# Two transformer layers on eight cores: a rounding operation to ScalarE, a product to GpSimd, and re-ordered copies

## The diff under test

The unit that rounding to FP4 uses was made by VectorE from the exponent bits of the divided value. For the weights ScalarE now writes `abs(x) * (2^22 - 8)` into a buffer that the transposed weights use later, and VectorE keeps the two rounding operations; activations and hidden values round as before. In a unit `u`, ScalarE copies the up half from PSUM into `h_raw` behind the tanh, VectorE makes the activation alone, and GpSimd multiplies in place in `h_raw`. The two banks are then given back when the activation is made and when the copy is done, and no longer with the product. The row copies are two list entries, the first for the rounded parts and the second for the other two passes. In layer 0's scores the masks are added after all heads of the step. The bias rows' load is a step of its own, later in ScalarE's list. The lists of all engines are ordered anew.

```diff
+        def round_by(link, xn, unit_of):
+            link(v.scalar_tensor_tensor(xn, unit_of, ROUND_C, xn, ALU.max, ALU.add))
+            return v.scalar_tensor_tensor(xn, unit_of, ROUND_C, xn, ALU.max, ALU.subtract)
...
@@ sync
-                    for n, (of_q, of_k) in enumerate(PASSES):
+                    for n in (1, 2) if step in begun else (0,):
+                        of_q, of_k = PASSES[n]
...
@@ orders, SP
-negmax.0.0 negmax.0.1 rows.1.0 rows.1.1 negmax.0.2 rows.1.2 negmax.0.3 negmax.1.0 negmax.1.1 rows.1.3
+negmax.0.0 negmax.0.1 rows.1.0 rows.1.0 rows.1.1 rows.1.1 negmax.0.2 negmax.0.3 negmax.1.0 rows.1.2 rows.1.2 rows.1.3 rows.1.3
...
@@ gpsimd
+                elif kind == "u":
+                    pool.wait_ge(*at("act_ready", step))
+                    pool.tensor_tensor(h_part(h_raw, n), f_tanh[n % 2], h_part(h_raw, n), ALU.mult).then_inc(sems["h_ready"], 1)
...
@@ tensor, scores of layer 0 (the same for the transposed scores)
-                            if m % per_bank == per_bank - 1:
-                                last = pe.matmul(cols[:, m + 1 - per_bank:m + 1, n - P:n], identb[:, :], repeated(mask_q, per_bank), ...
+                    if a == 0:
+                        for m in range(0, len(heads), per_bank):
+                            last = pe.matmul(cols[:, m:m + per_bank, n - P:n], identb[:, :], repeated(mask_q, per_bank), ...
...
@@ tensor, u
-                    bank_reader[banks] = [at("h_ready", step)] * 2
+                    bank_reader[banks] = [at("act_ready", step), at("tanh_ready", step)]
...
@@ scalar
-                    if i == 0:
-                        act.dma_start(biases[:, :], d["biases"]).then_inc(prep_small, 16)
...
-                    act.activation(f_tanh[w], ps[:, s, 0:HALVES[w][1]], ACT.Tanh, scale=0.5).then_inc(sems["tanh_ready"], 1)
+                    act.wait_ge(*at("hq_ready", ("hq", i - 1, step[2], 3)))
+                    act.activation(f_tanh[w], ps[:, s, 0:wide], ACT.Tanh, scale=0.5)
+                    copy(h_part(h_raw, step[2]), ps[:, s + 1, 0:wide]).then_inc(sems["tanh_ready"], 1)
+                elif kind == "biases":
+                    act.dma_start(biases[:, :], d["biases"]).then_inc(sems["biases_in"], 16)
+                elif kind == "wq":
+                    act.wait_ge(*at("wq2", ("wq", i, 1)))
+                    act.wait_ge(*at("wt_lo", ("wt", i - 2, 1)))
+                    act.activation(wt_raw[i % 2][:, 0:w.shape[-1]], w, ACT.Abs, scale=ABS_SCALE).then_inc(sems["wq_unit"], 1)
...
@@ vector
-                    ch.link(stt(half, half, 1.0, ps[:, s, 0:wide], ALU.add, ALU.mult))
-                    dve.wait_ge(*at("hq_ready", ("hq", i - 1, n, 3)))
-                    tt(h_part(h_raw, n), half, ps[:, s + 1, 0:wide], ALU.mult).then_inc(sems["h_ready"], 1)
+                    stt(half, half, 1.0, ps[:, s, 0:wide], ALU.add, ALU.mult).then_inc(sems["act_ready"], 1)
...
-                    quant_round(ch.link, w).then_inc(sems["wq3"], 1)
+                    round_by(ch.link, w, wt_raw[i % 2][:, 0:w.shape[-1]]).then_inc(sems["wq3"], 1)
```

More of the change, by code:

```diff
@@ L39 @@
 ROUND_C = 1.5 * 2.0**22
+ABS_SCALE = 2.0**22 - 8
 TIE_DOWN = 1.0 - 2.0**-22
@@ L131 @@
     "PE": """
[L132 to L156, removed]
+warm.10@0 tp.0.0@7 warm.1@0 tp.0.1@4 warm.13@0 qk.0.0@3 qk.0.1@0 warm.15@1 v.0@2 max.0.0.0@3 max.0.0.1@0 tp.1.0@5
@@ new lines @@
+tp.1.1@2 warm.4@6 negmax.0.0@3 wt.0.0@6 wt.0.1@5 max.0.1.0@0 max.0.1.1@1 qk.1.0@4 negmax.0.1@6 max.0.2.0@3
+max.0.2.1@0 exp.0.0.0@6 exp.0.0.1@5 warm.1@2 negmax.0.2@4 max.0.3.0@3 max.0.3.1@6 pv.0.0.0@2 pv.0.0.1 warm.2@0
+out.0.0@2 exp.0.1.0@0 exp.0.1.1@4 negmax.0.3@2 max.1.0.0@6 max.1.0.1@2 warm.1@5 wt.1.0@5 max.1.0.2@0 wt.1.1@7
+max.1.0.3@3 qk.1.1@5 pv.0.1.0@0 pv.0.1.1 negmax.1.0@7 max.1.1.0@3 exp.0.2.0@1 max.1.1.1@6 max.1.1.2@3 max.1.1.3@0
+exp.0.2.1@2 exp.0.3.0@5 exp.0.3.1@4 wt.2.0@2 wt.2.1@3 negmax.1.1@7 max.1.2.0@5 out.0.1@2 max.1.2.1@0 max.1.2.2@5
@@ new lines @@
+max.1.2.3@2 pv.0.2.0@1 pv.0.2.1 exp.1.0.0@5 out.0.2@4 warm.1@0 negmax.1.2@7 max.1.3.0@0 exp.1.0.1@5 exp.1.0.2@3
+pv.0.3.0@7 pv.0.3.1 v.1@0 max.1.3.1@1 out.0.3@5 max.1.3.2@6 wt.3.0@0 wt.3.1@4 exp.1.0.3@2 pv.1.0.0@3 exp.1.1.0@5
+exp.1.1.1@0 pv.1.0.1 pv.1.0.2 pv.1.0.3 exp.1.1.2@6 max.1.3.3@4 exp.1.1.3@3 pv.1.1.0@2 wt.4.0@0 exp.1.2.0@6 out.1.0@1
+exp.1.2.1@4 pv.1.1.1 pv.1.1.2 tpF.1.0@3 wt.4.1@6 pv.1.1.3 negmax.1.3@5 u.1.0@0 u.1.1@3 out.1.1@7 exp.1.2.2@1
+exp.1.2.3@6 exp.1.3.0@4 pv.1.2.0@3 pv.1.2.1 pv.1.2.2 pv.1.2.3 tpF.1.1@7 exp.1.3.1@1 exp.1.3.2@5 out.1.2@0
@@ new lines @@
+exp.1.3.3@4 wt.5.0@1 pv.1.3.0@2 pv.1.3.1 pv.1.3.2 pv.1.3.3 u.1.2@5 out.1.3@0 u.1.3@1 hT.1.0@5 wt.5.1@0 warm.15@3
+dn.1.0@0 hT.1.1@4 warm.12@3 tpF.2.0@7 dn.1.1 warm.1@3 u.2.0@1 hT.1.2@7 u.2.1@4 dn.1.2@6 hT.1.3@1 warm.1@3 tp.2.0@3
+tpF.2.1@0 dn.1.3 u.2.2@2 u.2.3@4 tp.2.1@0 warm.1@7 hT.2.0@7 warm.1@1 qk.2.0@1 qk.2.1@4 dn.2.0@0 hT.2.1@3 v.2@7
+warm.1@6 dn.2.1 max.2.0.0@2 max.2.0.1@4 warm.2@6 hT.2.2@1 warm.1@6 negmax.2.0@3 max.2.1.0@4 max.2.1.1@0 dn.2.2@2
+hT.2.3@5 exp.2.0.0@3 negmax.2.1@6 max.2.2.0@0 dn.2.3 exp.2.0.1@5 max.2.2.1@0 tp.3.0@4 pv.2.0.0@5 pv.2.0.1
@@ new lines @@
+exp.2.1.0@6 tp.3.1@3 negmax.2.2@0 max.2.3.0@4 qk.3.0@1 out.2.0@7 exp.2.1.1@5 max.2.3.1@3 qk.3.1@0 negmax.2.3@5
+pv.2.1.0@3 pv.2.1.1 exp.2.2.0@6 exp.2.2.1@4 out.2.1@1 max.3.0.0@2 max.3.0.1@6 exp.2.3.0@4 exp.2.3.1@1 pv.2.2.0@3
+pv.2.2.1 negmax.3.0@7 max.3.1.0@4 out.2.2@3 max.3.1.1@0 pv.2.3.0@7 pv.2.3.1 v.3@6 negmax.3.1@0 max.3.2.0@2
+max.3.2.1@0 exp.3.0.0@6 exp.3.0.1@3 out.2.3@2 exp.3.1.0@0 tpO.2.0@7 pv.3.0.1@6 pv.3.0.2 pv.3.0.3 negmax.3.2@5
+tpO.2.1@1 max.3.3.0@3 max.3.3.1@6 wo.2.0@5 wo.2.1@4 out.3.0@0 exp.3.1.1@1 negmax.3.3@6 exp.3.2.0@3 exp.3.2.1@6
@@ L157 @@
+pv.3.1.1@2 pv.3.1.2 pv.3.1.3 tpF.3.1@0 exp.3.3.0@3 out.3.1@1 tpF.3.0@2 pv.3.2.1@7 pv.3.2.2 pv.3.2.3 exp.3.3.1@3
+c.3.0@1 out.3.2@7 c.3.1@2 pv.3.3.1@7 pv.3.3.2 pv.3.3.3 c.3.2@5 out.3.3@6 c.3.3@2 tpO.3.0@4 tpO.3.1@3 dc.3.0@5
+wo.3.0@0 wo.3.1@7 c.3.4@3 c.3.5@7 dc.3.1 dc.3.2 dc.3.3 warm.4@1 tpF.4.1@6 tpF.4.0@0 dc.3.4 dc.3.5 c.4.0@2 c.4.1@4
+c.4.2@7 warm.4@1 c.4.3@2 c.4.4@7 dc.4.0@0 c.4.5@3 dc.4.1 dc.4.2 dc.4.3 warm.2@1 dc.4.4 warm.1@1 dc.4.5
 """,
     "ACT": """
-w0.0 w0.1 tp.0.0 tp.0.1 qk.0.0 qk.0.1 v.0 kpad.1.0 tp.1.0 tp.1.1 wt.0.0 wt.0.1 negmax.0.0 qpad.1.0 bload.0
@@ L160 @@
[L160 to L169, removed]
@@ L170 @@
-c.3.3 tpO.3.0 tpO.3.1 c.3.4 h1.3.3 c.3.5 h1.3.4 h1.3.5 tpF.4.0 tpF.4.1 c.4.0 c.4.1 h1.4.0 c.4.2 h1.4.1 h1.4.2 c.4.3
-c.4.4 h1.4.3 c.4.5 h1.4.4 h1.4.5
+w0.0 w0.1 tp.0.0 tp.0.1 qk.0.0 qk.0.1 wq.0.2 qpad.1.0 kpad.1.0 v.0 tp.1.0 tp.1.1 negmax.0.0 wt.0.0 wt.0.1 qk.1.0
+negmax.0.1 wq.1.2 wload.2 exp.0.0.0 exp.0.0.1 kpad.1.1 pv.0.0.1 negmax.0.2 bload.0 bload.1 negmax.0.3 exp.0.1.0
+exp.0.1.1 wt.1.0 wt.1.1 wq.2.2 qpad.1.1 wload.3 negmax.1.0 qk.1.1 pv.0.1.1 exp.0.2.0 bsplit.0 exp.0.2.1 exp.0.3.0
+wt.2.0 wt.2.1 bsplit.1 wload.4 negmax.1.1 exp.0.3.1 pv.0.2.1 exp.1.0.0 wq.3.2 negmax.1.2 exp.1.0.1 pv.0.3.1 v.1
@@ new lines @@
+exp.1.0.2 wt.3.0 wt.3.1 wq.4.2 exp.1.0.3 exp.1.1.0 exp.1.1.1 pv.1.0.3 wload.5 exp.1.1.2 exp.1.1.3 wt.4.0 exp.1.2.0
+exp.1.2.1 tpF.1.0 pv.1.1.3 wt.4.1 negmax.1.3 u.1.0 u.1.1 wq.5.2 exp.1.2.2 exp.1.2.3 exp.1.3.0 pv.1.2.3 tpF.1.1
+exp.1.3.1 exp.1.3.2 exp.1.3.3 pv.1.3.3 wt.5.0 u.1.2 u.1.3 wt.5.1 hT.1.0 hT.1.1 tpF.2.0 hT.1.2 u.2.0 u.2.1 hT.1.3
+tp.2.0 tpF.2.1 biases.0 u.2.2 tp.2.1 u.2.3 hT.2.0 qk.2.0 qk.2.1 hT.2.1 hT.2.2 negmax.2.0 hT.2.3 exp.2.0.0 negmax.2.1
+exp.2.0.1 tp.3.0 pv.2.0.1 tp.3.1 negmax.2.2 exp.2.1.0 qk.3.0 exp.2.1.1 qk.3.1 negmax.2.3 pv.2.1.1 exp.2.2.0
@@ L172 @@
+exp.2.2.1 exp.2.3.0 exp.2.3.1 pv.2.2.1 negmax.3.0 pv.2.3.1 negmax.3.1 exp.3.0.0 exp.3.0.1 exp.3.1.0 tpO.2.0 pv.3.0.3
+negmax.3.2 tpO.2.1 negmax.3.3 exp.3.1.1 exp.3.2.0 exp.3.2.1 pv.3.1.3 tpF.3.1 exp.3.3.0 tpF.3.0 pv.3.2.3 exp.3.3.1
+c.3.0 c.3.1 h1.3.0 pv.3.3.3 h1.3.1 c.3.2 tpO.3.0 tpO.3.1 c.3.3 h1.3.2 h1.3.3 c.3.4 c.3.5 h1.3.4 h1.3.5 tpF.4.1
+tpF.4.0 c.4.0 c.4.1 h1.4.0 c.4.2 h1.4.1 h1.4.2 c.4.3 c.4.4 h1.4.3 c.4.5 h1.4.4 h1.4.5
 """,
     "DVE": """
-kpad.0.0 kpad.0.1 ln.0.0.0 ln.0.1.0 vpad.0 ln.0.1.1 ln.0.0.1 w0.0 tp.0.0 tp.0.1 w0.1 tp.0.0 tp.0.1 ln.1.0.0 wq.0.0
@@ L175 @@
[L175 to L188, removed]
+kpad.0.0 kpad.0.1 ln.0.0.0 ln.0.1.0 ln.0.0.1 ln.0.1.1 tp.0.0 w0.0 tp.0.1 w0.1 tp.0.1 tp.0.0 wq.0.0 ln.1.1.0 ln.1.0.0
@@ new lines @@
+qk.0.0 qk.0.1 vpad.0 ln.1.0.1 wq.0.3 ln.1.1.1 max.0.0.0 max.0.0.1 wq.1.0 max.0.1.0 max.0.1.1 qk.1.0 max.0.2.0
+max.0.2.1 wq.1.3 max.0.3.0 max.0.3.1 out.0.0 wq.2.0 max.1.0.0 max.1.0.1 max.1.0.2 max.1.0.3 wq.2.3 max.1.1.0 qk.1.1
+max.1.1.1 max.1.1.2 max.1.1.3 wq.3.0 max.1.2.0 out.0.1 max.1.2.1 max.1.2.2 max.1.2.3 out.0.2 max.1.3.0 wq.3.3 wq.4.0
+max.1.3.1 out.0.3 max.1.3.2 lnF.1.0.0 lnF.1.1.0 wq.4.3 lnF.1.0.1 xq.1.0.0 max.1.3.3 xq.1.0.2 lnF.1.1.1 out.1.0
+xq.1.1.0 tpF.1.0 wq.5.0 xq.1.1.2 u.1.0 out.1.1 u.1.1 wq.5.3 hq.1.0.0 hq.1.1.0 tpF.1.1 out.1.2 hq.1.0.2 hq.1.1.2
@@ new lines @@
+out.1.3 u.1.2 lnF.2.0.0 lnF.2.1.0 u.1.3 hq.1.2.0 lnF.2.0.1 lnF.2.1.1 hT.1.0 xq.2.0.0 xq.2.1.0 xq.2.0.2 hT.1.1
```

(28 more changed lines are left out.)

64 lines of the change are left out of this document (35 added, 29 removed).

## The computation

```python
x = x + attn0(layernorm(x))   # causal, 16 heads of 16, width 256
x = x + ffn0(layernorm(x))    # silu(gate) * up, FP4 quantised operands, 704 hidden
x = x + attn1(layernorm(x))   # window of 64, biases on q, k, v, o
x = x + ffn1(layernorm(x))    # int8 weights, 768 hidden

def fp4_quant_dequant(x):                      # blocks of 16 along the last dim
    scale = max(max(abs(xb)) / 6, 1e-12)
    return nearest_on(GRID, abs(xb / scale)) * sign(xb) * scale

def fp4_linear(x, w):
    return fp4_quant_dequant(x) @ fp4_quant_dequant(w).T

h = silu(fp4_linear(x, w_gate)) * fp4_linear(x, w_up)
y = fp4_linear(h, w_down)
```

## The kernel as it stood

| | |
|---|---|
| time, median of 3 (least, most) | 210.21 us (208.57 to 211.09) |
| profiled execution: its time, span of the slowest core | 210.33 us, 208.2 us |
| busy in the span: TensorE, VectorE, ScalarE, GpSimd | 182.2, 169.3, 97.0, 90.7 us |
| share of the chain that ended last: PE, DVE, issue, DMA, POOL | 47%, 35%, 8%, 4%, 3% |
| mean granted TensorE clock, core 0 | 0.956 of full speed |

### Profiler output for the unedited kernel

The page is one execution under the profiler, slowest core; times in us unless marked ns, Lnnn a source line. Parts: engine busy times, 40 slices in busy tenths (PEclk is TensorE's granted clock), DMA queues, the critical chain, the costliest instruction groups (busy, mean ns, idle before and its releaser), DMA issues.

```text
span 208.2 us, 4229 instructions; the slowest of 8 cores (202.5 to 208.2 us)
## 1 busy us (share of the span) xinstructions
PE 182.2 (88%) x1487; PEld 147.7 (71%) x1487; DVE 169.3 (81%) x355; ACT 97.0 (47%) x184; POOL 90.7 (44%) x134
## 2 busy tenths in 40 slices
...
GB/s 162 235 6 144 158 146 181 162 80 50 1 80 70 0 72 0 1 3 259 45 3 0 0 0 30 126 26 128 154 144 159 7 4 1 3 0 3 50 2 50
DMA packets 11860, 14.30 MB, mean 69 GB/s; under 512 B 1280, under 2 KB 10688, under 8 KB 11840
## 3 DMA queue, kind: packets, MB, share of 16 engines
...
## 4 chain that ended last, share of the span: by engine, by line
PE 47%; DVE 35%; issue 8%; DMA 4%; POOL 3%; ACT 0%; POOLq 0%; SPq 0%; DVEq 0%; ACTq 0%
PE ps L973 5%; DVE negm L1244 5%; PE ps L810 4%; DMA rows<-qk 4%; PE ps L881 4%; DVE q_inv L543 3%; PE ps L860 3%; DVE work L1154 3%; DVE work L557 3%; DVE q_neg L544 3%; PE ps L777 3%; PE ps L821 3%; PE ps L741 2%; PE ps L816 2%; PE ps L856 2%
## 5 line engine op out<-in xcount | busy, mean ns | idle before, releaser
L1244 DVE TENSOR_REDUCE negm<-ps 128x4 f32<-128x768 f32 (+4 forms) x40 | 39.4, 1002 | 11.5 <-PE ps L813 6.7
L1064 ACT ACTIVATE work<-ps 128x1024 f32<-128x1024 f32 (+3 forms) x40 | 32.2, 830 | 20.6 <-PE ps L852 10.1
L669 POOL TENSOR_TENSOR ln_rs<-ln_ve,neg_half 128x1 f32<-128x1 f32 x16 | 9.7, 608 | 57.7 <-DVE ln_ve L1150 57.5
L561 POOL TENSOR_TENSOR work<-work,q_scale 128x768 f32<-128x768 f32 (+4 forms) x18 | 17.4, 970 | 31.7 <-DVE work L558 31.5
L810 PE MATMUL ps<-rows 127*128 127x128 f32 (+3 forms) x64 | 19.9, 416 | 3.5 <-DMA rows<-qk 3.5
L741 PE MATMUL ps<-identb 128*128 128x512 bf16 x57 | 19.2, 467 | 2.2 <-POOLq L624 2.2
L848 PE MATMUL ps<-rows 128*128 128x256 f32 (+1 forms) x96 | 18.1, 315 | 2.5 <-DVE work L1294 1.0
L996 ACT ACTIVATE work<-ps 128x256 f32<-128x256 f32 (+2 forms) x30 | 12.9, 430 | 15.9 <-PE ps L881 10.4
L848 PEld LDWEIGHTS ps<-rows 128*128 128x128 f32 x96 | 14.3, 201 | 5.0 <-issue 2.3
L551 POOL TENSOR_TENSOR work<-work,q_inv 128x768 f32<-128x768 f32 (+4 forms) x18 | 17.3, 963 | 0.0
L881 PE MATMUL ps<-work 128*32 128x256 f32 (+3 forms) x352 | 17.2, 321 | 0.0
...
## 6 DMA issues: line engine op xcount, KB each, us to landing
...
```

The lines of the kernel that those rows point to most:

```text
L561: return eng.tensor_tensor(blocks(dst), blocks(xn), per_block(q_scale[w], xn.shape[-1] // BLK), ALU.mult)
L1064: act.activation(dst, head_columns(s, n, heads)[:, :, skip:n], ACT.Exp, scale=HD ** -0.5)\
L1244: dve.tensor_reduce(dst, src, AX_X, ALU.max, negate=True).then_inc(sems["max_done"], 1)
```

## Expected

The prediction took a nearly full VectorE to bound the kernel from 56 to 95 and 112 to 130 us. Taking 5.4 us off it, less 1.6 given back and 0.4 for new waits, gave 210.2 - 3.4 = 206.8 us, range 203.0 to 211.0.

## On the chip

New time over old: 0.9389, so faster.

| | before | after |
|---|---|---|
| time, median | 210.4 us | 197.34 us |
| ratio, 95% interval | | 0.9389 (0.9314 to 0.9464) |
| spans of the eight cores | 202.5 to 208.2 us | 194.8 to 195.4 us |
| mean granted TensorE clock by core | 0.956 to 0.987 | 0.997 to 1.0 |
| TensorE dummy matmuls | 57 | 94 |

The time fell by 6.1%, or 13.1 us; 3.4 us were forecast. One execution of 214.85 us, with one die at a clock of 0.82 to 0.87, is left out of the ratio (the median without it is 197.21 us), and slow ones like it, five of ten in one experiment, are left out of the experiments' times. Engine work hardly changed in sum, but the cores, which before differed by 5.7 us, now agree within 0.6 us.

What follows compares the result with a forecast made beforehand.

Steps and rivals of the forecast that it cites:

- Work off VectorE counts nearly in full where it is full: From 56 to 95 and 112 to 130 us, waits run along VectorE; 5.4 us removed there should save 3.4 net.
- Of the unit for rounding the weights only two of six pieces, 1.2 us, count: Only two 624 ns pieces lie behind 50 us; the earlier four fall where VectorE has gaps and row-copy transfers end waits.
- The products' 4.1 us come off the full engine, and 1.6 of them are given back: Eight up-half products leave VectorE in or between its full stretches, 4.1 us; ScalarE copies and hops return 1.6, 96 to 112 us.
- The row copies' two parts wait for the same things as before; nothing for them: The two parts stand adjacent in the queue's order, so by themselves their waits stay as before; credited nothing.
- The way to the slower side, products queued behind other work on GpSimd, 212.5 us: Products wait behind GpSimd divides and scalings; hidden quantisation starts later in four pairs, 1.5 us each: 212.5 us; slower 0.16.

## Review

### Why the prediction was wrong, and where it was right

The forecast was 206.8 us from 210.2, by work taken off a full VectorE; the time went to 197.34 us. The direction was right, the size a quarter of the true one. Three parts of the change, of nearly equal size, make most of the gain. Undone one at a time, they cost the changed kernel: the two operations given back to VectorE 4.5 us, the first q and k of layer 0's second half copied late again 4.6 us, and 31 dummy matmuls left out 3.8 us. All three undone together took 210.03 us, against 210.77 for the kernel before beside it. That the totals agree so well is in part chance. With the three undone TensorE reaches the hidden layer 3.1 us later than in the kernel before (79.6 against 76.5 us, median core), and the rest takes 2.3 us less (127.5 against 129.8). So some 2 us of the gain come from other parts of the new lists, and which ones stays open.

- *Work off VectorE counts nearly in full where it is full: 5.4 us less 1.6 and 0.4 given back, 3.4 in all.* The sum came near the 4.5 us measured, but by luck: one of its two terms was far too small and the other too large.
- *Of the unit for rounding the weights only two of six pieces, 1.2 us, count; the other four lie where VectorE has gaps.* This step failed. With the unit alone on VectorE the kernel took 201.05 us, 3.7 us more (2.9 by the median core's span). Of these 2.9 us, 2.5 were lost before the hidden layer's first product. In the changed kernel that stretch has few gaps left: VectorE is busy 11.82 of 12 us from 28 to 40 us on core 3, where it was busy 9.40 before. The gap read in the trace before was one that another part of the same change closed. One reading was off as well: three pieces lay behind 50 us, not two, as the one of 128x512 (0.43 us, at 63.66 us on core 0) was missed.
- *The products' 4.1 us come off the full engine, and 1.6 of them are given back.* The net was over-sized: going back from GpSimd to VectorE they cost 0.8 to 1.2 us beyond the unit. GpSimd takes 1009 ns for what VectorE did in 554, not the 840 that a product with a repeated operand of the same width had suggested; a row with two full operands, 1000 ns, stood in the trace before. The Trainium skill, "GPSIMD Engine Reference", section "Key points", has VectorE about twice as fast for elementwise work; the trace agrees, with 1.8. Nor is VectorE alone full there any more: in the changed kernel TensorE is busy 33.21 of 34 us from 53 to 87 us, against 34.69 of 39 in the same part before. That this caps what the products can give was not tried by itself.
- *The row copies' two parts wait for the same things as before; nothing for them.* This step failed. The split itself was never undone alone. But the step stopped at the sync queue's list and did not ask when the data that it moves are ready. ScalarE's copy of the first chunk of q and k moved from behind two exponentials to ahead of them (31.23 to 26.47 us on one core), and TensorE's wait for these rows, 2.9 us on the slowest core, went. Undoing that order cost 4.6 us; there TensorE waited 2.2 us for a PSUM bank in place of the transfer, so what the order is worth in the changed kernel is shown, and the exact wait of before is not reproduced.
- *TensorE's clock was not in the sum at all.* This is the other term put at nothing without a reason. The table ahead of the forecast had the clock at 0.956 on core 0, and the lists of the two kernels show the dummies grow from 57 to 94. Before, the eight cores lost clock at different places and ended between 202.5 us (clock 0.987) and 208.2 us (0.956), and the slowest sets the time. After, all have 0.997 or more. Without 31 of the dummies the clock fell to 0.50 from 20 to 24 us on the slowest core, and the time rose to 201.14 us. In the kernel before, TensorE on core 0 waited for a transfer, was busy 0.07 of 2 us from 38 to 40 us, and ran at 0.50 from 40 to 46 us. The Trainium skill, "TensorE: Matmul & The Clock Gate", section "HAM oscillation — how this bites in real kernels", tells of a kernel in which TensorE waits for a transfer and starts what follows at the lower clock; the trace agrees.
- *The way to the slower side, products queued behind other work on GpSimd, 212.5 us.* It did not come: both operations together gained 4.5 us.

The dummies are no gain by themselves: 31 of them put at the same places of the kernel before took 212.22 us, ratio 1.0057. There the transfer wait in the second half kept its place, the clock fell behind it (0.79 over 36 to 46 us on the slowest core), and the dummies delayed the first scores by about 2 us. In the changed kernel, where that wait is gone, the same number was worth 3.8 us.
